# A two-part float32 feature product: every second low part made by an accumulating transfer

## The diff under test

From tile 9 on, for every odd tile (16 of the last 31), VectorE makes only the weights' part of `low`. For the features ScalarE writes `-raw` rounded to f32r, which is `-high`, into `low`, right after it has written `high`; then GpSimd issues a transfer that adds `raw` onto it in place (128 rows of 4 KB, 512 KB). TensorE waits for this transfer beside VectorE's signal, and so does SyncE before it loads the slot anew. The loops over turns of the ring are written out, in all engines. `FEATURES` is `slice(H, ROW)`, the 1024 columns behind the weights.

```diff
@@ -43,9 +33,20 @@
 
 def split_through(t):
 
-    if isinstance(t, int) and t < RING:
+    if t < RING:
         return sum(len(p) for p in PIECES[:t + 1])
     return t + 1 + EXTRA
+
+
+def transferred(t):
+
+
+    return t >= RING and t % 2 == 1
+
+
+def transfers_through(t):
+
+    return sum(transferred(i) for i in range(t + 1))
 
 
 def feature_net_kernel(
@@ -107,6 +108,8 @@
         raw_loaded = [sem(f"raw_loaded{s}") for s in range(RING)]
         high_ready = sem("high_ready")
         low_ready = sem("low_ready")
+        negated = sem("negated")
+        raw_added = [sem(f"raw_added{s}") for s in range(RING)]
         tile_used = sem("tile_used")
         consts_set = sem("consts_set")
         params_loaded = sem("params_loaded")
@@ -138,14 +141,12 @@
                 for i, cols in enumerate(PIECES[s]):
                     arrival = piece_loaded[s][i] if s < FINE else raw_loaded[s]
                     sync.dma_start(raw[:, s, cols], packed_v[:, s, cols]).then_inc(arrival, 16)
-            with sync.Fori(1, TURNS) as turn:
-                for s in range(RING):
-
-
-                    sync.wait_ge(low_ready, split_through((turn - 1) * RING + s))
-                    sync.dma_start(raw[:, s, :],
-                                   packed_v[:, bass.ds(turn * RING + s, 1), :].rearrange("p t n -> p (t n)")
-                                   ).then_inc(raw_loaded[s], 16)
+            for t in range(RING, KT):
+                before = t - RING
+                sync.wait_ge(low_ready, split_through(before))
+                if transferred(before):
+                    sync.wait_ge(raw_added[before % RING], before // RING * 16)
+                sync.dma_start(raw[:, t % RING, :], packed_v[:, t, :]).then_inc(raw_loaded[t % RING], 16)
 
             sync.wait_ge(row_done, 1)
             sync.dma_start(out, out_sb[:, :]).then_inc(out_stored, 16)
@@ -169,6 +170,12 @@
             gpsimd.wait_ge(consts_set, 3)
             for dst, src in param_loads:
                 gpsimd.dma_start(dst, src).then_inc(params_loaded, 16)
+            for t in range(RING, KT):
+                if transferred(t):
+                    s = t % RING
+                    gpsimd.wait_ge(negated, transfers_through(t))
+                    gpsimd.dma_start(low[:, s, FEATURES].bitcast(f32), raw[:, s, FEATURES],
+                                     accum_op=ALU.add).then_inc(raw_added[s], 16)
 
         @block.scalar
         def _(act):
@@ -180,12 +187,15 @@
                 for i, cols in enumerate(PIECES[s]):
                     act.wait_ge(piece_loaded[s][i] if s < FINE else raw_loaded[s], 16)
                     split_high(s, cols)
-            with act.Fori(1, TURNS) as turn:
-                for s in range(RING):
-                    act.wait_ge(raw_loaded[s], turn * 16 + loaded_before(s))
-
-                    act.wait_ge(tile_used, (turn - 1) * RING + s + 1)
-                    split_high(s)
+            for t in range(RING, KT):
+                s = t % RING
+                act.wait_ge(raw_loaded[s], t // RING * 16 + loaded_before(s))
+
+                act.wait_ge(tile_used, t - RING + 1)
+                split_high(s)
+                if transferred(t):
+                    nc.scalar.activation(low[:, s, FEATURES], raw[:, s, FEATURES], ACT.Copy,
+                                         scale=-1.0).then_inc(negated, 1)
 
         @block.vector
         def _(dve):
@@ -201,10 +211,9 @@
                     pieces_done += 1
                     dve.wait_ge(high_ready, pieces_done)
                     split_low(s, cols)
-            with dve.Fori(1, TURNS) as turn:
-                for s in range(RING):
-                    dve.wait_ge(high_ready, split_through(turn * RING + s))
-                    split_low(s)
+            for t in range(RING, KT):
+                dve.wait_ge(high_ready, split_through(t))
+                split_low(t % RING, W_COLS if transferred(t) else slice(0, ROW))
 
             for g in range(GROUPS):
                 dve.wait_ge(group_done, g + 1)
@@ -276,13 +285,11 @@
 
                 pe.wait_ge(low_ready, split_through(s))
                 tile(s)
-            with pe.Fori(1, TURNS - 1) as turn:
-                for s in range(RING):
-                    pe.wait_ge(low_ready, split_through(turn * RING + s))
-                    tile(s)
-            for s in range(RING - GROUPED):
-                pe.wait_ge(low_ready, split_through(KT - RING + s))
-                tile(s)
+            for t in range(RING, KT - GROUPED):
+                pe.wait_ge(low_ready, split_through(t))
+                if transferred(t):
+                    pe.wait_ge(raw_added[t % RING], t // RING * 16)
+                tile(t % RING)
 
             def grouped(g):
 
@@ -308,6 +315,9 @@
 
 
             pe.wait_ge(low_ready, split_through(KT - 1))
+            for t in range(KT - GROUPED, KT):
+                if transferred(t):
+                    pe.wait_ge(raw_added[t % RING], t // RING * 16)
             pe.wait_ge(params_loaded, PARAMS)
             for g in range(GROUPS):
                 grouped(g)
```

More of the change, by code:

```diff
@@ L35 @@
 W_COLS = slice(0, H)
+FEATURES = slice(H, ROW)
 WHITE = slice(H, H + BATCH)
```

## The program it belongs to

```python
# B = 512, IN = 5120, H = 256; W1 is (32, 512), W2 (32, 32), W3 (1, 32), all float32
wh = jnp.clip(white_features @ W_ft.T, 0.0, 1.0)
bh = jnp.clip(black_features @ W_ft.T, 0.0, 1.0)
x = jnp.concatenate([wh, bh], axis=1)
x = jax.nn.relu(x @ W1.T + b1)
x = jax.nn.relu(x @ W2.T + b2)
return (x @ W3.T + b3) * side_to_move[:, None]
```

## Baseline

| What | us |
| --- | --- |
| median of 3 runs (lowest, highest) | 122.1 (121.86, 122.88) |
| span of the profiled execution | 120.1 |
| TensorE matmul busy, 533 matmuls | 116.1 |
| VectorE busy, 69 instructions | 65.4 |
| ScalarE busy, 50 instructions | 53.7 |
| GpSimd busy, 23 instructions | 8.9 |
| last `high` begins at | 93.4 |

### One profiled run, no edit

How to read it: one execution, slowest core, us unless ns; L and a number is a source line. 1 busy time by engine, 2 the same in 40 slices (tenths; PEclk the granted TensorE clock), 3 DMA queues, 4 the chain that set the end, 5 groups by cost and what they waited for, 6 DMA issues and landing times.

```text
span 120.1 us, 1511 instructions
## 1 busy us (share of the span) xinstructions
PE 116.1 (97%) x533; PEld 93.6 (78%) x533; DVE 65.4 (54%) x69; ACT 53.7 (45%) x50; POOL 8.9 (7%) x23
## 2 busy tenths in 40 slices
PE   5979999999999999999999999999999999999993
PEld 2568878888888888888888888888888888888860
DVE  0467489978999844455555544445555500022241
ACT  4486677857787555544444455554444400000000
POOL 7992000000000000000000000000000000000000
PEclk9999999999999999999999999999999999999999
DMA  3999999999999999997787888700000000000000
GB/s 93 284 308 335 404 420 420 420 406 411 418 414 416 414 409 418 414 401 246 237 235 247 264 263 242 227 0 0 0 0 5 0 0 0 0 0 0 0 0 1
DMA packets 7578, 26.34 MB, mean 219 GB/s; under 512 B 1280, under 2 KB 2056, under 8 KB 7576
## 3 DMA queue, kind: packets, MB, share of 16 engines
q1 hardware_dynamic: 7064, 26.22, 59.1%
q0 software_dynamic: 512, 0.09, 0.6%
HBM read 26.30 MB, written 0.00 MB: 219 GB/s over the span
## 4 chain that ended last, share of the span: by engine, by line
PE 93%; DMA 3%; SPq 1%; ACT 1%; DVE 0%; issue 0%
PE acc L235 90%; DMA raw<-packed 3%; PE l_ps L299 1%; SPq L140 1%; ACT high L176 1%; PE l_ps L322 0%; PE l_ps L306 0%; PE l_ps L327 0%; DVE l_sb L219 0%; DVE out_sb L221 0%
## 5 line engine op out<-in xcount | busy, mean ns | idle before, releaser
L193 DVE TENSOR_TENSOR low<-raw,high 128x1280 fp32r<-128x1280 f32 (+2 forms) x49 | 60.7, 1247 | 34.3 <-ACT high L176 33.2
L176 ACT ACTIVATE high<-raw 128x1280 fp32r<-128x1280 f32 (+2 forms) x49 | 52.5, 1077 | 40.1 <-PE acc L235 29.7
L235 PE MATMUL acc<-high 128*128 128x512 f32 (+1 forms) x162 | 51.5, 391 | 0.8 <-ACT high L176 0.8
L235 PE MATMUL acc<-high,low 128*128 128x512 f32 (+1 forms) x162 | 51.0, 388 | 0.0
L235 PE MATMUL acc<-low,high 128*128 128x512 f32 (+1 forms) x162 | 49.9, 386 | 0.0
L235 PEld LDWEIGHTS acc<-high 128*128 128x128 f32 x162 | 30.5, 191 | 8.0 <-ACT high L176 1.6
L235 PEld LDWEIGHTS acc<-high,low 128*128 128x128 f32 x162 | 30.5, 189 | 6.2
L235 PEld LDWEIGHTS acc<-low,high 128*128 128x128 f32 x162 | 30.1, 188 | 6.2
L212 DVE TENSOR_SCALAR clipped<-acc 128x128 f32<-128x128 f32 x16 | 3.5, 282 | 16.3 <-PE acc L235 16.3
L229 PE MATMUL l_ps<-zeros 128*128 128x512 bf16 x3 | 1.5, 626 | 1.2 <-DVE zeros L196 1.2
L171 POOL DMA_DIRECT2D w_diag<-w2t x4 | 2.0, 505 | 0.0
(11 more groups left out here) (17 smaller groups left out, 4.3 us busy)
## 6 DMA issues: line engine op xcount, KB each, us to landing
raw<-packed SPq DMA_DIRECT2D x36, 640.0 KB, 9.5
raw<-packed SPq DMA_DIRECT2D x7, 256.0 KB, 4.5
raw<-packed SPq DMA_DIRECT2D x6, 128.0 KB, 3.0
w_sb<-w1t POOLq DMA_DIRECT2D x1, 64.0 KB, 3.5
w_diag<-w2t POOLq DMA_DIRECT2D x4, 4.0 KB, 4.8
w_diag<-w3t POOLq DMA_DIRECT2D x4, 0.1 KB, 5.0
b_col<-b POOLq DMA_DIRECT2D x4, 0.1 KB, 5.1
stm_sb<-side_to_move POOLq DMA_DIRECT2D x1, 2.0 KB, 3.1
```

Source lines behind the costliest of these rows:

```text
L176: nc.scalar.activation(high[:, s, cols], raw[:, s, cols], ACT.Copy).then_inc(high_ready, 1)
L193: nc.vector.tensor_tensor(low[:, s, cols], raw[:, s, cols], high[:, s, cols].bitcast(f32), ALU.subtract).then_inc(low_ready, 1)
L235: return nc.tensor.matmul(acc[side * HB + hb][:, cols], w[:, s, hb * P:(hb + 1) * P], x[:, s, start + cols.start:start + cols.stop], start ...
```

## Forecast, written ahead of the run

The prediction took TensorE to bound the kernel, with the additions making transfers outlast it: 122.1 us plus 5 us for the late last products and part of the ninth tile's wait gave 127 us, range 121.6 to 141.

## Measured

Slower: a run takes 7.4% more time than it did.

The changed kernel takes 131.9 us (median of four runs, 130.15 to 133.32) against 122.1 us: 1.074 times the time, 95% interval 1.066 to 1.083. The ratio is of the fast runs alone, without the one of 133.32 us, which is over 1.5% above the fastest. The profiled execution's span is 130.0 us against 120.1.

The account below looks back on a forecast made before the run.

Parts of the forecast that it names:

- TensorE had nothing to gain from a shorter VectorE: Whole span: TensorE binds, one matmul following another at about 222 ns; VectorE idles about half, so its shorter work gains nothing.
- an addition counts twice, and a pair of tiles then outlasts TensorE: Per pair of tiles: an addition reads its destination too, so 2.5 us; the pair needs 5.7 us against TensorE's 5.3.
- the way to the other side: All transfers: an addition costs no more than a plain move, the eight slots absorb the waits, time stays at 122.2 us.
- end of transfers at 87 us: End of the transfers, if an addition costs no more than a plain move: all end near 87 us.
- 140 us for an addition at the price of three moves: All transfers: if an addition costs three moves or more, transfers bind throughout and the time goes to 140 us.
- those wait for the last addition, so they begin 4 to 6 us late: Last four tiles' products: begun near 104 us before, they wait for additions ending near 108 us, 4 to 6 us late.
- the wait at the ninth tile: Ninth tile: its addition lands some microseconds after load and split, while TensorE's lead is short; part counted inside 5 us.
- the same 5 us: The forecast's whole added time, for the late last four tiles' products and part of the ninth tile's wait: 5 us.

## Review

### Why the prediction was right, and where its sum was short

**The cause.** The kernel became slower because an accumulating transfer takes 2.7 us of all 16 DMA engines for 512 KB, twice a copy's 1.35 us, and the engines were already full until 54 us. With 16 additions they stay full until 105 us; the last tile is split 11.5 us later than before, and its own addition then follows with nothing left to hide it. Put as a copy, with every step and wait kept (`low` then holds `raw`), the transfer brought the kernel to 123.2 us; with an eighth of the bytes and every step kept to 122.65 us; with the same 16 additions on buffers that nobody waits for, it took 126.7 us, or 125.6 where the granted clock was 1.00. In that last kernel the last `high` began at 104.4 us against 104.9, so it is the additions' time on the engines that makes the loads late, and not the loads' wait for them. The rest of the loss comes where TensorE waits for additions, above all for the last.

**Right: the forecast that TensorE had nothing to gain from a shorter VectorE.** VectorE's busy time fell from 65.4 to 48.3 us, and it bought nothing, as TensorE had been busy 97% of the span. With an eighth of the bytes added VectorE had the same short work, and the kernel took 122.65 us.

**Right: an addition counts twice, and a pair of tiles then outlasts TensorE.** The forecast had 2.5 us an addition and 5.7 us a pair against TensorE's 5.3. Measured are 2.7 us an addition; and from 54 to 76 us, 1.84 MB a pair at 321 GB/s make 5.7 us; GpSimd issued an addition every 5.66 us from 45.2 to 107.5 us. Alone on the engines, the last addition took 2.8 us of them and the last copy 1.3. The forecast put the DMA share at 1.0 from 16 us on; in the kernel before that holds to 54 us, and then it fell to 0.81. The Trainium skill's page "Collectives: The Full Stack", section "The bandwidth ceiling: the fold count and why AG ≠ RS ≠ AR", says of ReduceScatter, in which the DMA engines add, that it is slower than AllGather, in which they copy, because "the add needs **two source reads**", with a measured ratio of 1.93 for four ranks in a ring. The trace agrees with the ratio: 2.7 over 1.35 is 2.0, here for a transfer within the core's own SBUF. That the second read is what doubles it, no run here shows.

**Right: the way to the other side.** The forecast said that an addition at a plain move's price would be absorbed at 122.2 us. The copy gave 123.2 us: absorbed but for about 1 us, and its trace has one wait of TensorE of 1.2 us, near 31 us, released by VectorE. The forecast's end of transfers at 87 us does not quite follow from its terms (30 tiles at 1.6 us and 16 moves at 1.3 us behind the first 20 us end near 89). Its 140 us for an addition at the price of three moves was given no sum. By the same terms the transfers would end near 129 us; the last four tiles' products and the small layers took 16 us before, so an estimate is 145 us. No run tried it.

**Too small: "those wait for the last addition, so they begin 4 to 6 us late".** This step took the last addition as the end of a full stream of transfers, near 108 us. The engines' time was about right: 15 additions and all loads were through by about 106 us, and one more addition at 2.7 us makes 109. But the last addition can't stand in the stream: it needs its own tile loaded, rounded and negated first. The last load landed at 105 us, the engines fell idle, the addition was issued at 107.5 and landed at 112.0. In the profiled executions the last four tiles' products begin at 112.23 us instead of 104.03, 8.2 us late. These parts make up the 9.9 us between the spans (130.0 and 120.1):

- 3.7 us from what came before the last tile's split. With the last `high` done at 106.2 us, VectorE's 1.49 us would have given the full low part at about 107.7 us, against 104.03. With the 16 additions on buffers that nobody waits for, TensorE began them at 107.25 us, so late loads alone give 3.2 us. But in the changed kernel TensorE itself was as late: with waits of 2.7 us at 33 us and 1.0 us later for earlier additions, it ended its other tiles only at 108.3 us. Either cause would give most of this part, and the line between it and the next is good to about 0.6 us.
- 4.5 us from the last addition's own row (112.23 less 107.7): negation 1.05 us, 0.3 us to the issue, 4.5 us from the issue to the landing with no load beside it, and 0.25 us more to the first matmul, against VectorE's 1.49 us. With this addition alone left out, the kernel took 126.6 instead of 131.9 us.
- 1.7 us from the clock. After 3.9 us without a matmul the granted clock was 0.83 from 112 to 114 us and 0.66 from 114 to 118 (means of stretches in which it stood partly at 2.4 and partly at 1.2 GHz), 13 matmuls in 4 us where 19 fit at 1.00. From the first to the last matmul of the last four tiles it took 12.4 us (112.2 to 124.6) instead of 10.7 (104.0 to 114.7). The forecast had no term for it.

**Not additive: the wait at the ninth tile.** The forecast put part of it into the same 5 us. It is there (the first wait of TensorE for an addition lasts 2.7 us, at 33 us), but in the changed kernel the end is set by the transfers, so TensorE would only have waited longer at the end. With the last addition left out, in the profiled execution of 127.2 us, it did cost: TensorE reached the last tiles without a wait at 109.4 us, 1.2 us after VectorE had the last low part ready, so the early pause and the lower clock behind it (0.79 from 32 to 40 us; the 18 matmuls behind the pause took 5.8 us, and 4.1 at the full clock) set the time. A pause of the same kind need not lower the clock. In that execution 2.4 us without a matmul were followed by 0.87, 0.50 (1.2 GHz throughout) and 0.78 in the three stretches of 2 us from 34 us on; in the changed kernel 2.7 us at 33 us, and with the additions on buffers that nobody waits for 2.6 us at 107 us, were followed by 1.00. What decides between them is not shown, nor how much the early pause varies from one execution to the next.

### What to carry to other kernels

An accumulating transfer is no free adder. Price it at twice its bytes on the DMA engines, which is what 512 KB within SBUF measured here, add this to the loads over the stretch in which they run, and compare with the bound engine's pace before looking at which compute engine it relieves. For the last tiles of a stream count the whole row of steps behind the last load, not the engines' mean, since nothing hides it; leaving the last tile to VectorE was worth 5.3 of the 9.8 us. If a wait of some microseconds falls ahead of a dense row of matmuls, widen the range for the clock behind it: here pauses of 3.9 and of 2.4 us were each followed by some 1.7 us lost to a lower clock, and pauses of 2.6 and 2.7 us by none.

### What the runs showed beyond what was expected

GpSimd's issue of an addition lasts 0.86 us and that of the copy of the same shape 0.53 us, though both make the same 2816 packets on the queue with the parameters. The issues (count, KB each, median us to landing) and the landings, with the additions and with the copy in their place:

```profile
low<-raw POOLq DMA_DIRECT2D x16, 512.0 KB, 8.8
...
DMA to landing us min/median/max: 4.5/8.8/9.8
```
```profile
low<-raw POOLq DMA_DIRECT2D x16, 512.0 KB, 7.1
...
DMA to landing us min/median/max: 2.8/7.1/8.0
```

Alone, the addition landed 4.5 us after its issue, and the fastest copy 2.8 us after (the last one, alone, 2.9). Of the 1.7 us between them 0.33 is GpSimd's longer issue, and the rest is near the 1.35 us that an addition takes more of the engines. The Trainium skill's page "DMA: Bandwidth & Descriptors", section "Anatomy of one DMA — SWDGE (gpsimd) path", fits transfers on this path at 2.0 us plus the bytes at 436 GB/s, an estimate of 3.2 us for 512 KB. The copy's 2.8 us is 0.4 us under it. With the bytes counted twice the same fit gives an estimate of 4.4 us, and the trace's 4.5 us agrees.

An addition of an eighth of the bytes still took 6.7 us to land at the median, against 8.8 us: behind loads, the delay of one transfer says little of its cost. And the loads' own landing went up to 19.6 us at the median of the large ones (9.5 before) with the additions on buffers that nobody waits for, with TensorE at 1.00 of its clock and full until 98 us.
